# Layer 1 experts of a two-layer MetaFormer kernel: high and low parts one unit later, down groups one tile later, output two tiles later

## The chip, the cores and the metric

The kernel runs on one core of a Trainium2 chip. The core has a tensor engine (PE, matrix multiplication into PSUM), a vector engine (DVE), a scalar engine (ACT), a GpSimd engine (POOL) and a sync engine (SP), which here only issues transfers. Each engine works through its own instructions in order, and they wait for each other with semaphores. The metric is the device time of one execution in microseconds (us).

## The reference, cut to what matters

The model has two layers. Each adds a convolution block and then a mixture-of-experts feed-forward block to an activation of 16 x 64 x 28 x 28, that is 12,544 tokens of 64 channels. The change lies in the expert block of the second layer, layer 1: 8 experts, 682 hidden channels, and each token goes to its two best experts.

```python
t = layernorm(tokens)                      # 12544 x 64
p = softmax(t @ router_w.T); top 2, normalised
h1 = einsum('nc,ehc->neh', t, w1)          # up, w1: 8 x 682 x 64
h3 = einsum('nc,ehc->neh', t, w3)          # up, w3
h  = silu(h1) * h3
y  = einsum('neh,ech->nec', h, w2)         # down
out = einsum('ne,nec->nc', gates, y)       # sum over the two experts of a token
```

Only the two chosen experts of a token are computed.

## The kernel before, in words

**Tiles.** A router writes each token twice into a table in DRAM that is sorted by expert. The expert stage of layer 1 reads that table in 56 tiles of 512 rows, and every tile belongs to one expert. A tile is loaded by SP into one of four buffers (a ring, so tile i uses buffer v = i % 4): a transposing transfer for the tokens, one for the row numbers, one for the expert's down weights. The hidden channels are cut into six chunks of up to 128, and two chunks make a unit, so a tile has three units, p = 0, 1, 2. Most instructions work on a whole unit, 128 partitions x 1024 elements. Numbers are kept to nearly float32 by splitting them into a high and a low float16 part, and each product is made from both.

**One unit.** These helpers in `wide_experts` each wait for their inputs with semaphores:

- `up(i, v, p, w, e)` on PE (L912): the matmuls of unit p with w1 (w = 0) or w3 (w = 1), four of them, or two for (2, 1). They go into three PSUM areas `duo`, which are reused round and round: up(0,1) and up(1,0) wait for `hidden` of unit 2 of the tile before, up(1,1) for silu(0), up(2,0) for hidden(0), up(2,1) for silu(1).
- `silu(i, v, p)` on ACT (L1283): from PSUM into `SILW`.
- `hidden(i, v, p)` on DVE (L1879; unit 2 in two instructions, L1882 and L1885): product of silu with the second up result. It waits until the low parts of the same unit of the tile before are done, because it overwrites what they read.
- `high(i, v, p)` on ACT (L1289): the float16 high part, after `hidden` and after the `down` of the same unit one tile earlier.
- the low part, float32 minus high part, in `low_wide` (L334): on DVE for half of unit 0, all of unit 1 and the short tail of unit 2, and on POOL for the other half of unit 0 and the first half of unit 2. Both wait for `high` alone.
- `down(i, v, p)` on PE (L932): 16 matmuls of 128 columns (12 for unit 2), after the low parts of the unit from both engines. Ahead of one of its calls in each tile PE reads the number of the next tile's expert from memory into a register (`expert(i + 1)`).

After down(2), `output` on ACT (L1295) and `join` on DVE (L1866) make the tile's result, and join raises `y_ready`. POOL's `scatter` (L605) then writes the tile out with four indirect transfers, two at a time, to rows whose numbers DVE has put into `DIS` with `route_words` (L1860). `route_words` of tile i overwrites the numbers of tile i-4 and so waits until that tile's transfers have landed. SP loads tile i after `y_ready` of tile i-4.

**Order.** The order on each engine is written by hand, and the stage runs in loops of four tiles. Before the change, in tile i:

- PE: up(0,0), up(0,1), down(1) of i-1, up(1,0), up(1,1), down(2) of i-1, up(2,0), up(2,1), down(0) of i.
- ACT: high(2) of i-1, silu(0), high(0), silu(1), output of i-1, silu(2), high(1).
- DVE: low(2) of i-1, hidden(0), route_words, low(0), hidden(1), join of i-1, hidden(2), low(1).
- POOL: low(2) of i-1, half a scatter of i-2, low(0), the other half of that scatter.

After the 56 tiles the rest of the scatters runs, SP loads the scattered rows back, and they are weighted and added to the activation.

Of the kernel before, what the change touches and what calls it, by code (L numbers as in the profile page):

```python
# [95 lines left out]
def program(nc, x_in, d, out):  # L96
    ctx = ExitStack()
    with ctx:
# [5 lines left out]
        def sem(name):  # L104
            if name not in sems:
                sems[name] = ctx.enter_context(nc.semaphore(name))
            return sems[name]
# [215 lines left out]
        def low_wide(eng, i, p, part):  # L323
            l = L1
            if part == "tail":
                out, s = slice(0, l.tail), slice(l.gap, l.gap + l.tail)
                cols = slice(l.S, 2 * l.S)
                high, dst = HHW[p][s, cols], HHW[p][out, cols]
            else:
                s = slice(0, P)  # L330
                cols = {"both": slice(0, 2 * l.S), "first": slice(0, l.S), "second": slice(l.S, 2 * l.S)}[part]
                high, dst = HHW[p][s, cols], HLOW[p][s, cols]
            eng.wait_ge(sem("hidden_high"), unit_event(i, p))
            return eng.tensor_tensor(dst, HIDW[p][s, cols], high, ALU.subtract)  # L334
# [189 lines left out]
        def _(pool):  # L524
# [46 lines left out]
            for l in LAYERS:  # L571
                t = l.tag
                if l is L1:
                    with pool.Fori(0, NCT) as t_:
                        pool.wait_ge(sem("norm_centered"), NCT + t_ + 1)
                        pool.tensor_tensor(B[:, col(t_)], A[:, col(t_)], A[:, col(t_)], ALU.mult)\
                            .then_inc(sem("norm_squared"), 1)


                def dispatch(c, piece, k):  # L580
                    for n in piece_tiles(c, piece):
                        pool.indirect_dma_start(scr[t], bass.IndirectOffsetOnAxis(ap=IDX[:, k, n:n + 1], axis=0),  # L582
                                                ROWS[:, n, :], None).then_inc(sem(f"{t}_dispatched{piece}"), 16)

                for c in range(len(CHUNKS)):
                    pool.wait_ge(sem("rows_tagged"), chunk_events(l, c))
                    pool.wait_ge(sem("slots_found"), TOPK * chunk_events(l, c) - 1)
                    for piece in range(2):
                        dispatch(c, piece, 0)
                    pool.wait_ge(sem("slots_found"), TOPK * chunk_events(l, c))  # L590
                    for piece in range(2):

                        r = piece_tiles(c, piece)
                        n = slice(r.start, r.stop)
                        pool.wait_ge(sem(f"{t}_dispatched{piece}"), dispatched(c, piece, 0))
                        link(pool.tensor_copy(ROWS[:, n, C:C + 1].rearrange("p t o -> p (t o)"), ROUTE[:, 1, n]))
                        dispatch(c, piece, 1)

                parts = max(len(l.pool_lows), 1)

                def scatter(i, v, part):
                    pool.wait_ge(sem("y_ready"), tile_event(l, i + 1))
                    settle(pool)
                    for q in range(part * l.QS // parts, (part + 1) * l.QS // parts):
                        pool.indirect_dma_start(ybuf[t], bass.IndirectOffsetOnAxis(ap=DI[t][v][:, q:q + 1], axis=0),  # L605
                                                YG[t][v][:, q, :], None, bounds_check=TOPK * TOKENS - 1, oob_is_err=False)\
                            .then_inc(sem(f"{t}_scattered{v}"), 16)

                def tile(i, v):

                    for n in range(parts):
                        if l.pool_lows:
                            low_part(pool, l, i, v, l.pool_lows[n])
                        back = 1 if n == parts - 1 else 2
                        if not isinstance(i, int) or i >= back:
                            scatter(i - back, (v - back) % l.ring, (n + 1) % parts)

                def wide_tile(i, v):

                    if not isinstance(i, int) or i >= 1:  # L620
                        low_wide(pool, i - 1, 2, "first").then_inc(sem("pool_low"), 1)
                    if not isinstance(i, int) or i >= 2:
                        scatter(i - 2, (v - 2) % l.ring, 0)
                    low_wide(pool, i, 0, "second").then_inc(sem("pool_low"), 1)
                    if not isinstance(i, int) or i >= 2:
                        scatter(i - 2, (v - 2) % l.ring, 1)

                one = tile if l is L0 else wide_tile
                for v in range(l.ring):
                    one(v, v)  # L630
                with pool.Fori(1, l.turns) as turn:
                    for v in range(l.ring):
                        one(turn * l.ring + v, v)
                for i in range(l.turns * l.ring, l.tiles):
                    one(i, i % l.ring)
                if l is L1:
                    low_wide(pool, l.tiles - 1, 2, "first").then_inc(sem("pool_low"), 1)
                    scatter(l.tiles - 2, (l.tiles - 2) % l.ring, 0)
                for part in range(1, parts):
                    scatter(l.tiles - 2, (l.tiles - 2) % l.ring, part)  # L640
                for part in range(parts):
                    scatter(l.tiles - 1, (l.tiles - 1) % l.ring, part)

                for n, groups in enumerate(YPIECES):
                    pool.wait_ge(sem(f"y_loaded{n}"), 32 * nth(l))
                    for a, b in groups:
                        pool.tensor_tensor(by_token(B, a, b), by_token(B, a, b), gates(1, a, b), ALU.mult)\  # L647
                            .then_inc(sem("y1_gated"), 1)
# [3 lines left out]
        def _(pe):  # L652
# [235 lines left out]
            def wide_experts():  # L888
                l = L1
# [50 lines left out]
                def tile(i, v, e, following):  # L940

                    upcoming = None
                    back = None if isinstance(i, int) and i == 0 else (i - 1, (v - 1) % l.ring)
                    up(i, v, 0, 0, e)
                    up(i, v, 0, 1, e)
                    if back:
                        down(*back, 1)
                    up(i, v, 1, 0, e)
                    up(i, v, 1, 1, e)
                    if back:  # L950
                        down(*back, 2)
                    up(i, v, 2, 0, e)
                    up(i, v, 2, 1, e)
                    if following:
                        upcoming = expert(i + 1)
                    down(i, v, 0)
                    return upcoming

                def some_tiles(i, n):
# [8 lines left out]
                    some_tiles(turn * l.ring, l.ring)  # L968
                peeled = (l.turns - 1) * l.ring
                some_tiles(peeled, l.tiles - peeled)  # L970
                for p in (1, 2):
                    down(l.tiles - 1, (l.tiles - 1) % l.ring, p)

            def experts(l):
# [122 lines left out]
        def _(act):  # L1097
# [177 lines left out]
            def wide_experts():  # L1275
                l = L1
# [18 lines left out]
                    act.activation(YG[t][v], down_out(l, v)[:, :, 0, :], ACT.Copy, scale=SCL[:, 13:14]).then_inc(sem("y_high"), 1)  # L1295

                def tile(i, v):
                    back = None if isinstance(i, int) and i == 0 else (i - 1, (v - 1) % l.ring)
                    if back:
                        high(*back, 2)  # L1300
                    silu(i, v, 0)
                    high(i, v, 0)
                    silu(i, v, 1)
                    if back:
                        output(*back)
                    silu(i, v, 2)
                    high(i, v, 1)

# [7 lines left out]
                    tile(i, i % l.ring)  # L1316
                end = l.tiles - 1, (l.tiles - 1) % l.ring
                high(*end, 2)
                output(*end)

            def experts(l):
# [68 lines left out]
        def _(dve):  # L1390
# [461 lines left out]
            def wide_experts():  # L1852
# [35 lines left out]
                def low(i, p):  # L1888
                    low_wide(dve, i, p, ("first", "both", "tail")[p]).then_inc(sem("hidden_low"), 1)

                def tile(i, v):
                    back = None if isinstance(i, int) and i == 0 else (i - 1, (v - 1) % l.ring)
                    if back:
                        low(back[0], 2)
                    hidden(i, v, 0)
                    route_words(i, v)
                    low(i, 0)
                    hidden(i, v, 1)
                    if back:
                        join(*back)  # L1900
                    hidden(i, v, 2)
                    low(i, 1)

# [7 lines left out]
                    tile(i, i % l.ring)  # L1911
                end = l.tiles - 1, (l.tiles - 1) % l.ring
                low(end[0], 2)
                join(*end)

            def experts(l):
# [129 lines left out]
```

## Time and profile before

| what | value |
|---|---|
| time, median of 3 runs | 1688.09 us (1686.91 to 1689.6) |
| time of the profiled execution | 1688.76 us |
| span of its profile, first to last instruction | 1687.0 us |
| layer 1 expert stage in it | from 1097.1 us to about 1646 us |
| busy in the 50 us from 1300 us on | PE 41.79, DVE 42.13, ACT 33.87, POOL 37.02 us |
| granted clock of PE in those 50 us | 1.00, that is 2.4 GHz |

The profile is of one execution. A line of the timeline begins with the start in us, counted from the first instruction, and the duration in us; then come engine, source line, operation, the buffer written, an arrow, the buffers read, and the number of instructions merged into the line. In brackets stand the idle time of the engine just before it and what ended that. PEld is the weight load that goes ahead of matmuls and overlaps them. A line of the kernel can be that of a helper: L334 is every low part, of DVE or POOL. Busy time is an average; what a change in a stage is worth follows from which wait ends last there.

### The profile page before, as it was taken

The numbers are of one execution on the slowest core, as the hardware profiler recorded it, in microseconds if no ns is written. First come the engines' busy times: TensorE is split into PE (matmuls) and PEld (weight loads), VectorE is DVE, ScalarE is ACT, GpSimd is POOL, SyncE is SP. The second block draws the span as 40 slices with busy tenths as digits, with TensorE's granted clock in tenths as the row PEclk, the third lists the DMA queues.
The fourth block names the chain that finished last, engine by engine and source line by source line (L and its number), as shares of the span: only waits on it lengthen the run. The fifth ranks groups of instructions, "written<-read, shape, count | busy, mean of one in ns | idle before, by whom it ended". The sixth has DMA issues, their size and how long they took to land.

```text
span 1687.0 us, 27568 instructions
## 1 busy us (share of the span) xinstructions
PE 1001.7 (59%) x6672; PEld 610.7 (36%) x6673; DVE 1000.4 (59%) x1773; ACT 707.9 (42%) x1093; POOL 1090.3 (65%) x1061
## 2 busy tenths in 40 slices
PE   6784532200567777639746222088888888888865
PEld 1342421200343343336544222044444444444434
DVE  5767567510444444438555461078888888888865
ACT  2322221300555555501222143066667666676750
POOL 5001777777577777763277787647777777777774
PEclk9896555555655555569755555599999999999997
DMA  4000000310222222150000521112121211112108
GB/s 85 4 0 4 25 25 26 86 32 26 56 69 63 63 65 63 44 153 0 7 26 27 105 72 45 28 40 45 43 51 43 53 45 47 49 44 52 45 15 229
DMA packets 178202, 84.41 MB, mean 50 GB/s; under 512 B 110670, under 2 KB 162955, under 8 KB 178156
## 3 DMA queue, kind: packets, MB, share of 16 engines
q1 hardware_dynamic: 150972, 57.43, 14.7%
q0 software_dynamic: 26944, 25.97, 5.1%
q10 hardware_dynamic: 240, 0.44, 0.1%
q8 instruction: 23, 0.38, 0.1%
q14 instruction: 23, 0.19, 0.0%
HBM read 30.07 MB, written 33.33 MB: 38 GB/s over the span
## 4 chain that ended last, share of the span: by engine, by line
POOL 41%; issue 35%; PE 10%; DVE 6%; DMA 4%; SPq 1%; POOLq 1%; ACT 1%; DVEq 0%; ACTq 0%
POOL rows_ffn L582 21%; POOL y_ffn L605 20%; PE bank L758 5%; DMA y_ffn<-A,DIS 2%; DMA B<-y_ffn 1%; PE bank L1068 1%; SPq L510 1%; PE bank L677 1%; PE bank L683 1%; PE bank L728 1%; PE bank L720 1%; POOL A L334 0%; DVE A L1996 0%; POOLq L605 0%; DVE STATS L1434 0%
## 5 line engine op out<-in xcount | busy, mean ns | idle before, releaser
L582 POOL DMA_INDIRECT rows_ffn<-ROWS,IDX x392 | 399.1, 1018 | 287.8 <-DVE IDX L1682 166.5
L605 POOL DMA_INDIRECT y_ffn<-A,DIS x450 | 458.7, 1019 | 137.4 <-issue 102.4
L912 PE MATMUL bank<-RINS,WSTK 128*128 128x512 f16 x1232 | 314.0, 382 | 127.5 <-DMA IDS<-rows_ffn 69.3
L1289 ACT ACTIVATE A<-B 128x1024 f16<-128x1024 f32 x168 | 177.6, 1057 | 167.3 <-DVE B L1879 123.0
L334 DVE TENSOR_TENSOR A<-B,A 128x512 f16<-128x512 f32 x168 | 197.6, 1176 | 63.2 <-ACT A L1289 59.6
L334 POOL TENSOR_TENSOR A<-B,A 128x512 f16<-128x512 f32 x112 | 156.8, 1400 | 107.4 <-ACT A L1289 107.4
L912 PEld LDWEIGHTS bank<-RINS,WSTK 128*128 x1232 | 113.7, 97 | 262.7 <-issue 187.4
L1879 DVE SCALAR_TENSOR_TENSOR B<-bank,SCL,B 128x1024 f32<-128x1024 f32 x112 | 143.8, 1284 | 99.3 <-ACT B L1283 97.5
L932 PE MATMUL bank<-FB,A 128*128 128x128 f16 (+1 forms) x2464 | 167.2, 220 | 34.7 <-POOL A L334 23.6
L1283 ACT ACTIVATE B<-bank,SCL 128x1024 f32<-128x1024 f32 x168 | 185.2, 1103 | 0.0
L932 PEld LDWEIGHTS bank<-FB,A 128*128 128x128 f16 (+1 forms) x2464 | 144.0, 98 | 95.6 <-POOL A L334 40.4
L997 PE MATMUL bank<-XS,WSTK 128*128 128x256 f16 x452 | 114.1, 405 | 49.7 <-DVE A L1939 44.9
L986 PE MATMUL bank<-ident,RINS 128*128 128x128 f16 x226 | 42.0, 287 | 121.8 <-DMA RINS<-rows_ffn 89.7
L1939 DVE SCALAR_TENSOR_TENSOR A<-bank,FB,A 128x256 f32<-128x256 f32 x113 | 54.6, 484 | 98.6 <-ACT A L1335 91.2
L1327 ACT ACTIVATE XS<-bank 128x256 f16<-128x256 f16 x113 | 43.4, 384 | 143.0 <-PE bank L986 141.6
L1922 DVE TENSOR_SCALAR DIS<-RINS 128x2 uint32<-128x2 int32 x113 | 19.1, 169 | 118.4 <-DMA y_ffn<-A,DIS 118.4
L997 PEld LDWEIGHTS bank<-XS,WSTK 128*128 x452 | 52.4, 117 | 85.3 <-issue 73.9
L758 PE MATMUL bank<-PAD,CW 128*128 (+1 forms) x432 | 78.9, 344 | 6.3 <-ACT PAD L1158 6.3
L986 PEld LDWEIGHTS bank<-ident,RINS 128*128 128x128 f16 x226 | 17.1, 109 | 166.4 <-issue 125.0
L1013 PE MATMUL bank<-FB,A 128*128 128x128 f16 x452 | 68.5, 304 | 5.2 <-DVE A L1928 5.0
L785 PE MATMUL bank<-X,ones_mean 128*128 128x512 f32 (+1 forms) x52 | 44.0, 978 | 41.7 <-DVE X L1580 41.0
L1068 PE MATMUL bank<-ident,A 128*128 128x128 f32 x196 | 36.5, 297 | 49.4 <-POOL B L647 42.3
(255 smaller groups left out, 1604.3 us busy)
## 6 DMA issues: line engine op xcount, KB each, us to landing
FB<-RES SPq DMA_DIRECT2D x56, 192.0 KB, 2.2
RINS<-rows_ffn SPq DMA_DIRECT2D x113, 65.0 KB
y_ffn<-A,DIS POOLq DMA_INDIRECT x450, 2.2
rows_ffn<-ROWS,IDX POOLq DMA_INDIRECT x392, 2.2
A<-y_ffn SPq DMA_DIRECT2D x10, 512.0 KB, 7.5
B<-y_ffn SPq DMA_DIRECT2D x10, 512.0 KB, 7.4
FB<-RES SPq DMA_DIRECT2D x113, 33.5 KB
X<-in_x SPq DMA_DIRECT2D x8, 392.0 KB, 9.3
```

What stands on the lines that cost most here:

```text
L334: return eng.tensor_tensor(dst, HIDW[p][s, cols], high, ALU.subtract)
L582: pool.indirect_dma_start(scr[t], bass.IndirectOffsetOnAxis(ap=IDX[:, k, n:n + 1], axis=0), ROWS[:, n, :], None).then_inc(sem(f"{t}_dispat ...
L605: pool.indirect_dma_start(ybuf[t], bass.IndirectOffsetOnAxis(ap=DI[t][v][:, q:q + 1], axis=0), YG[t][v][:, q, :], None, bounds_check=TOPK ...
L758: m = pe.matmul(ps[bank + u][:, 0:CT], CW[i][:, t, :], PAD[:, bass.ds(j, 1), u * ROWSH + ky:u * ROWSH + ky + ROWSH, kx:kx + W] .rearrange( ...
L912: m = pe.matmul(duo[places[p, w]][:, h * l.S:(h + 1) * l.S], WSTK[:, bass.ds(e * l.stk + (2 * n + part) * P, P)], XSW[v], start=(part == 0 ...
L932: m = pe.matmul(ps[6 + v % 2][:, q * P:(q + 1) * P], part[p][0:r, at], w, start=(k == 0 and q == 0 and part is HHW), stop=last, skip_group ...
L986: m = pe.transpose(XT[u][:, q * P:(q + 1) * P], RIN[t][v][:, q, 0:C].bitcast(F16), ident16[:, :])
L997: m = pe.matmul(ps[1 + 2 * w + parity(u, k)][0:l.sizes[k], 0:l.S], WSTK[:, bass.ds(e * l.stk + ((w * l.K + k) * 2 + part) * l.R, l.sizes[k])],
L1013: m = pe.matmul(ps[5 + u][:, q * P:(q + 1) * P], part[b][0:r, q * P:(q + 1) * P], w, start=(k == 0 and q == 0 and part is HH), stop=(k == ...
L1283: act.activation(SILW[b], duo[(0, 2, 1)[p]], ACT.Silu, scale=SCL[:, 11:12]).then_inc(sem("silu"), 1)
L1289: act.activation(HHW[p], HIDW[p], ACT.Copy).then_inc(sem("hidden_high"), 1)
L1879: dve.scalar_tensor_tensor(HIDW[p], src, SCL[:, 12:13], SILW[b], ALU.mult, ALU.mult)\
```

## The change

It reorders the four engines' work within layer 1's expert stage and changes no instruction of it. Every `high` moves behind the next unit's `silu`, and DVE's `low` behind the next unit's `hidden`. All three `down` groups of a tile now run in the next tile. `output` and `join` come two tiles after their tile, `scatter` three. The new order in tile i:

- PE: up(0,0), up(0,1), down(0) of i-1, up(1,0), up(1,1), down(1) of i-1, up(2,0), up(2,1), down(2) of i-1.
- ACT: silu(0), high(2) of i-1, silu(1), high(0), output of i-2, silu(2), high(1).
- DVE: hidden(0), low(2) of i-1, route_words, hidden(1), low(0), join of i-2, hidden(2), low(1).
- POOL: low(2) of i-1, half a scatter of i-3, low(0), the other half of that scatter.

```diff
@@ POOL, wide_tile
                     if not isinstance(i, int) or i >= 1:
                         low_wide(pool, i - 1, 2, "first").then_inc(sem("pool_low"), 1)
-                    if not isinstance(i, int) or i >= 2:
-                        scatter(i - 2, (v - 2) % l.ring, 0)
+                    if not isinstance(i, int) or i >= 3:
+                        scatter(i - 3, (v - 3) % l.ring, 0)
                     low_wide(pool, i, 0, "second").then_inc(sem("pool_low"), 1)
-                    if not isinstance(i, int) or i >= 2:
-                        scatter(i - 2, (v - 2) % l.ring, 1)
+                    if not isinstance(i, int) or i >= 3:
+                        scatter(i - 3, (v - 3) % l.ring, 1)
...
                     low_wide(pool, l.tiles - 1, 2, "first").then_inc(sem("pool_low"), 1)
+                    for part in range(parts):
+                        scatter(l.tiles - 3, (l.tiles - 3) % l.ring, part)
                     scatter(l.tiles - 2, (l.tiles - 2) % l.ring, 0)
@@ PE, tile
                     up(i, v, 0, 1, e)
                     if back:
-                        down(*back, 1)
+                        down(*back, 0)
                     up(i, v, 1, 0, e)
                     up(i, v, 1, 1, e)
                     if back:
-                        down(*back, 2)
+                        down(*back, 1)
                     up(i, v, 2, 0, e)
                     up(i, v, 2, 1, e)
                     if following:
                         upcoming = expert(i + 1)
-                    down(i, v, 0)
+                    if back:
+                        down(*back, 2)
                     return upcoming
...
-                for p in (1, 2):
+                for p in range(l.units):
                     down(l.tiles - 1, (l.tiles - 1) % l.ring, p)
@@ ACT, tile
-                    back = None if isinstance(i, int) and i == 0 else (i - 1, (v - 1) % l.ring)
-                    if back:
-                        high(*back, 2)
                     silu(i, v, 0)
+                    if not isinstance(i, int) or i >= 1:
+                        high(i - 1, (v - 1) % l.ring, 2)
+                    silu(i, v, 1)
                     high(i, v, 0)
-                    silu(i, v, 1)
-                    if back:
-                        output(*back)
+                    if not isinstance(i, int) or i >= 2:
+                        output(i - 2, (v - 2) % l.ring)
                     silu(i, v, 2)
                     high(i, v, 1)
...
                 high(*end, 2)
+                output(end[0] - 1, (end[1] - 1) % l.ring)
                 output(*end)
@@ DVE, tile
-                    back = None if isinstance(i, int) and i == 0 else (i - 1, (v - 1) % l.ring)
-                    if back:
-                        low(back[0], 2)
                     hidden(i, v, 0)
+                    if not isinstance(i, int) or i >= 1:
+                        low(i - 1, 2)
                     route_words(i, v)
+                    hidden(i, v, 1)
                     low(i, 0)
-                    hidden(i, v, 1)
-                    if back:
-                        join(*back)
+                    if not isinstance(i, int) or i >= 2:
+                        join(i - 2, (v - 2) % l.ring)
                     hidden(i, v, 2)
                     low(i, 1)
...
                 low(end[0], 2)
+                join(end[0] - 1, (end[1] - 1) % l.ring)
                 join(*end)
```

## Rows read from the trace of the kernel before

**Rows 1.** Waits, 1150 to 1600 us: us in total, times, longest

```profile
ACT A L1289 <- DVE B L1879: 105.7, 59, 2.2
DVE A L334 <- ACT A L1289: 50.1, 47, 1.1
```

**Rows 2.** Timeline of one tile, PE, DVE, ACT and POOL

```profile
1120.19 1.28 DVE L1879 SCALAR_TENSOR_TENSOR B<-bank,SCL,B 128x1024 f32<-128x1024 f32 x1
...
1121.51 1.06 ACT L1289 ACTIVATE A<-B 128x1024 f16<-128x1024 f32 x1 [2.13 <-DVE B L1879]
...
1122.47 1.10 ACT L1283 ACTIVATE B<-bank,SCL 128x1024 f32<-128x1024 f32 x1
1122.60 0.69 DVE L334 TENSOR_TENSOR A<-B,A 128x512 f16<-128x512 f32 x1 [1.05 <-ACT A L1289]
1122.65 1.66 POOL L334 TENSOR_TENSOR A<-B,A 128x512 f16<-128x512 f32 x1 [0.32 <-ACT A L1289]
...
1123.66 1.28 DVE L1879 SCALAR_TENSOR_TENSOR B<-bank,SCL,B 128x1024 f32<-128x1024 f32 x1 [0.36 <-ACT B L1283]
...
1124.57 0.91 PEld L932 LDWEIGHTS bank<-FB,A 128*128 128x128 f16 x16 [0.66 <-issue]
...
1124.86 0.47 DVE L1866 SCALAR_TENSOR_TENSOR A<-bank,SCL,A 128x256 f32<-128x256 f32 x1
...
1125.25 0.74 DVE L1882 SCALAR_TENSOR_TENSOR B<-bank,SCL,B 128x512 f32<-128x512 f32 x1
...
1126.01 0.76 DVE L1885 SCALAR_TENSOR_TENSOR B<-bank,SCL,B 42x512 f32<-42x512 f32 x1
1126.79 2.85 DVE L334 TENSOR_TENSOR A<-B,A 128x1024 f16<-128x1024 f32 x2
1126.80 1.06 ACT L1289 ACTIVATE A<-B 128x1024 f16<-128x1024 f32 x1 [0.76 <-DVE B L1885]
...
1126.90 1.03 PE L912 MATMUL bank<-RINS,WSTK 128*128 128x512 f16 x4 [0.38 <-DVE B L1885]
...
1127.94 1.16 POOL L334 TENSOR_TENSOR A<-B,A 128x512 f16<-128x512 f32 x1 [1.21 <-ACT A L1289]
...
1128.08 1.07 PE L932 MATMUL bank<-FB,A 128*128 128x128 f16 x16
...
1128.98 1.89 PE L912 MATMUL bank<-RINS,WSTK 128*128 128x512 f16 x8
1129.25 1.26 POOL L605 DMA_INDIRECT y_ffn<-A,DIS  x1 [0.16 <-issue]
...
1130.71 0.84 PE L932 MATMUL bank<-FB,A 128*128 128x128 f16 x12
```

**Rows 3.** Groups by line and shape, 1150 to 1600 us: busy us, mean ns

```profile
L334 DVE TENSOR_TENSOR A<-B,A 128x1024 f16<-128x1024 f32 x47 | 57.6, 1226 | 1.5
```

**Rows 4.** All instructions of line 1885: ns min/median/max, first and last start

```profile
L1885 DVE SCALAR_TENSOR_TENSOR B<-bank,SCL,B x56: 756/757/758, 1107.0 to 1632.3; 42x512 f32<-42x512 f32 x56
```

**Rows 5.** Timeline of the dispatch ahead of the stage, DVE and POOL

```profile
989.02 6.02 DVE L1832 TENSOR_TENSOR B<-B,SCP 128x5632 f32<-128x5632 f32 x1
989.17 6.70 POOL L582 DMA_INDIRECT rows_ffn<-ROWS,IDX  x1 [0.30 <-issue]
...
999.97 0.96 POOL L582 DMA_INDIRECT rows_ffn<-ROWS,IDX  x1 [0.30 <-issue]
1000.68 0.89 DVE L1842 TENSOR_TENSOR FB<-B,FB 128x704 f16<-128x704 f32 x1 [2.72 <-ACT FB L1260]
...
1023.09 0.22 POOL L596 COPY ROWS<-ROUTE 128x11 int32<-128x11 int32 x1
```

**Rows 6.** Timeline, POOL's last scatter transfer of the stage

```profile
1645.74 0.97 POOL L605 DMA_INDIRECT y_ffn<-A,DIS  x1 [0.30 <-issue]
```

**Rows 7.** All instructions of line 605: landing times of the scatter transfers

```profile
DMA to landing us min/median/max: 2.1/2.2/4.0
```

**Rows 8.** The page's costliest groups: layer 0's route words, and their waits

```profile
L1922 DVE TENSOR_SCALAR DIS<-RINS 128x2 uint32<-128x2 int32 x113 | 19.1, 169 | 118.4 <-DMA y_ffn<-A,DIS 118.4
```

## The prediction

> **What bounds the kernel now.** I read the list of waits over the expert stage first. Its longest entries are ACT's high waiting for DVE's hidden (105.7 us over 450 us) and DVE's low waiting for ACT's high (50.1 us) [rows 1]: two engines hand one unit to and fro. The timeline of one tile shows where. DVE ends hidden(0) at 1121.47 (1120.19 + 1.28), ACT makes high(0) at 1121.51, and DVE stands idle 1.05 us before low(0). ACT's silu(1) is queued behind high(0), so hidden(1) starts only at 1123.66, after another 0.36 us of idleness. From there DVE runs without a gap: join, hidden(2), low(1), low(2), until 1129.64 (1126.79 + 2.85) [rows 2]. So a tile is a chain of DVE work with one detour over ACT, 9.45 us in this tile. The mean comes from line 1885, once per tile: first start 1107.0, last 1632.3, 525.3 us for 55 steps, or 9.55 us a tile [rows 4]. The 0.1 us on top are loop turns.
>
> **What the change removes.** The instructions are the same; only the place of the waits moves. high(0) is no longer between silu(0) and silu(1) on the path to hidden(1), and low(0) follows hidden(1), by which time high(0) is made. Both idle stretches of DVE go: 1.05 + 0.36 = 1.41 us [rows 2]. DVE alone would then allow some 8.1 us. The question is what is late next.
>
> **What sets the tile afterwards.** I lay the new order out by hand, with time 0 at the end of hidden(2) of tile i-1 and all durations from [rows 2]. The hops between engines there: DVE to PE 0.13 (1126.77 to 1126.90), ACT to DVE 0.09 (1123.57 to 1123.66), DVE to ACT 0.03 (1126.77 to 1126.80). PE to ACT is not among them; its bounds are 0.03 and 0.13, and I take 0.05, nearer the hop into ACT.
>
> PE first. up(0,1) needs that hidden(2) and starts at 0.13. Eight such matmuls run 1.73 before the next group starts (1128.98 to 1130.71), so four take 0.86. down(0) of i-1 takes 0.90 (1128.08 to 1128.98), up(1,0) and up(1,1) 1.73, down(1) 0.90, and up(2,0) has its result after 1.03 (1126.90's row). The inputs of both downs have been ready for long, so nothing interrupts: 0.13 + 0.86 + 0.90 + 1.73 + 0.90 + 1.03 = 5.55. silu(2): 5.60 to 6.70. hidden(2) starts at 6.79 and its two parts end after 0.76 + 0.76, at 8.31. That closes the circle: **8.31 us a tile**, a loop through PE, ACT and DVE in place of DVE's row of work.
>
> The others must fit into it. ACT: silu(1) starts at 2.97 (up(1,0) at 1.89 + 1.03 + 0.05); with high(0) and output it ends by 2.97 + 1.10 + 1.06 + 0.47 = 5.60, just as silu(2) can start. DVE: low(1) takes 1.23 alone [rows 3], hidden(0) starts near 1.3 (up(0,1) has its result at 1.16), low(2) at 2.5, hidden(1) at 4.16 (silu(1) ends 4.07), low(0) 1.20 later at 5.36, join after it, done at 6.45. That leaves 0.34 before hidden(2) at 6.79. SP's loads go out one tile later and keep about two tiles of lead.
>
> **The shared port.** DVE's and POOL's low parts shut each other out. At 1122.60 DVE's low(0) starts 0.05 ahead and keeps its 0.69, while POOL's takes 1.66; at 1127.94 POOL starts first and keeps 1.16, and DVE's low(2) ends 0.54 after POOL's [rows 2]. A scatter transfer is held in the same way at its start: one that began at 989.17 behind a DVE instruction of 6.02 us ended at 995.87, 0.83 after it [rows 5]. So I follow POOL. PE's read of the next expert now stands ahead of down(2) of i-1; today it stands in front of down(0), where the weight loader idles 0.66 [rows 2]. With it up(0,0) of the next tile has its result near 8.0, silu(0) starts, high(2) ends at 1.7 of the next tile, and POOL's low(2) runs 1.80 to 2.95. DVE's low(2) waits for that and ends at 3.5; POOL's first transfer ends at 3.5 + 0.83 = 4.33, the second at 5.60. POOL goes from a transfer to a computation without a gap (the copy at 1023.09 has no idle time) [rows 5], so its low(0) comes at 5.61. DVE's low(0) came at 5.36 and goes first; POOL's ends near 7.1. The fourth transfer is due at 8.5, when low(1) (8.33 to 9.56) has the port, and ends at 10.39. This puts POOL's next low(2) at 2.08 and its low(0) at 5.9, so DVE keeps the lead: the order is stable, and POOL's holds hurt nobody. I call this **DVE first**.
>
> The Trainium skill (SBUF — State Buffer, section on two separate sides) says of this pair that whichever of the two engines starts first "gets the pair for the whole instruction". For the low parts the trace agrees, with 1.66 against 1.16; for a transfer it would speak against the change, see the rivals.
>
> **The ends.** Until POOL has scatters (three tiles) it is free earlier, so its low(0) starts first, which costs up to 0.6 us a tile; the first tile itself is shorter: together +1 us. After the last low(2), POOL has twelve transfers to issue instead of eight, 1.27 each (0.97 + 0.30 [rows 6]): +5.1 us, all on the path, because the load of the scattered rows waits for every one. POOL also comes to that low(2) some 0.9 us later: +0.9.
>
> **Sum.** 55 x (9.55 - 8.31) = 68.2. The profiled execution took 1688.76 us, 0.7 above the median: 1688.8 - 68.2 + 1 + 5.1 + 0.9 = 1627.6. Against the median that is 1627. I say **1628**.
>
> **Rivals.** *POOL first.* POOL's low(0) gets the port ahead of DVE's in every tile. high(0) ends near 5.02, so POOL could start at 5.1; it must only have finished its two transfers 0.25 us earlier than in my layout. Then DVE's low(0) waits to about 6.4, ends 0.54 later, join follows in 0.39, and hidden(2) starts near 7.4 instead of 6.79. The tile is 8.9, a gain of 55 x 0.65 = 36, less 5: 1658. For it: the margin is small, and the first tiles begin so. Once there, hidden(2) is later relative to silu(0), so POOL's low(2) starts at 1.2 and its transfers are done earlier, which feeds the order. Against it: at every turn of the loops, PE's part is late by some tenths, and one late start of POOL tips it into the other order, which holds itself with more margin. Mixtures lie between.
>
> *The route words wait for landings*, the rival on the slower side. A scatter now ends one tile later, and route_words must have its landing. In layer 0 this wait is 118.4 us over 113 tiles, all of that line's idleness [rows 8]. Transfers land after 2.2 us, 4.0 at most [rows 7]. My last transfer ends at 2.08 of the tile in which route_words is due at 3.8; landing 1.2 after its end (2.2 less 0.97), it is there at 3.3, so 0.5 is left. At 4.0 each time, route_words would come at 5.1, hidden(1) at 5.3 and hidden(2) near 7.6: 9.1 a tile, still a gain. The loss begins where landing takes some 2.2 us longer than the median, about 4.5; at 4.7 the tile is 9.8 and the kernel 1688.8 + 14 + 6 = 1709. The longest landing speaks against it.
>
> *A transfer that holds the port to its end.* In the settled order the second transfer ends near 5.9. If it held the port all its length, DVE's low(0), due at 5.36, would wait 0.54, 0.2 more than the slack: 8.5 a tile, 1628 + 55 x 0.2 = 1639. Against it: 0.89 us at 1000.68, a DVE instruction begun inside the transfer of 999.97, is no longer than its size asks, and that transfer kept its 0.96 [rows 5]. This is how the skill's rule would read for a transfer.
>
> *POOL as the bound.* Its own work is 2 x (1.16 + 0.16 + 0.97 + 0.30 + 0.97) = 7.1. If all three DVE low parts held it for their whole length (0.69 + 0.69 + 1.23, of which a transfer feels all but 0.1), it would need near 9.4 a tile: 1688.8 - 8 + 6 = 1687, no change. The layout has 1.2 of holds and almost 1 us of slack ahead of the last.
>
> **Chances and range.** DVE first 0.58; POOL first or mostly so 0.28; the held transfer 0.02; landings 0.05; POOL as the bound 0.03; 0.04 for what I have not seen. The forecast's own range is 1618 to 1640: the hop from PE to ACT moves it by -1 to +4 us; neighbours on DVE overlap by 0.08 where a start follows hidden(1) by 1.20 instead of 1.28 [rows 2], which may take 4 us off hidden(2); the small ends may be 2 less; tiles in the other order, or the held transfer, add up to 12. With POOL first at its upper end, 8.95 a tile, 1688.8 - 33 + 6 = 1662, and a few us of margin, the range is 1616 to 1666. A measurement of this kernel tells about 0.2%, 3.4 us. Faster: 0.58 + 0.28 + 0.02 and most of the unseen, 0.91; same 0.04; slower 0.05.
>
> **What would show it.** Line 1885 once every 8.3 us. No ACT wait on line 1879 of more than a few tenths; DVE's low(0) without an idle gap in front; PE idle mainly before up(0,1), on line 1885, near 0.5 us a tile. POOL's low(0) longer than 1.16 and DVE's 0.69 if DVE goes first; the other way round, DVE's near 1.6 and 8.9 us a tile, if POOL does. Transfers of 1.9 us behind low(1). The stretch from the last low(2) to the last scatter 5 us longer. The prediction is wrong if DVE waits in front of line 1860 on landings, or if hidden(2) waits for something other than silu(2).

## The result, and the profile after

The changed kernel takes 1648.16 us (median of 4 runs, 1645.53 to 1650.72) against 1688.21 us before: ratio 0.9763, 95% interval 0.9745 to 0.9780. That is faster, inside the range, and 20 us above the forecast. The profiled execution took 1650.72 us with a span of 1648.4 us, against 1688.76 and 1687.0.

Line 1885 of before is line 1888 of after. All its instructions (ns min/median/max, first and last start):

```profile
L1888 DVE SCALAR_TENSOR_TENSOR B<-bank,SCL,B x56: 756/757/758, 1106.7 to 1589.0; 42x512 f32<-42x512 f32 x56
```

That is 482.3 us for 55 steps, 8.77 a tile against 9.55 [rows 4]: 43 us less. The span lost only 38.6. Twelve transfers follow the last low part instead of eight, and from the start of that low part to the start of the last transfer it is 15.63 us (1590.98 to 1606.61) against 11.49, so the longer end gives back 4.1. These are the first and last rows of that end, in the timeline of POOL after:

```profile
1590.98 1.15 POOL L334 TENSOR_TENSOR A<-B,A 128x512 f16<-128x512 f32 x1 [0.86 <-ACT A L1292]
...
1606.61 0.97 POOL L605 DMA_INDIRECT y_ffn<-A,DIS  x1 [0.30 <-issue]
```

The waits of after, 1150 to 1570 us (us in total, times, longest), show another loop than before:

```profile
ACT B L1286 <- PE bank L914: 94.5, 48, 3.5
...
PE bank L914 <- DVE B L1888: 66.0, 48, 2.2
POOL A L334 <- ACT A L1292: 61.6, 93, 1.8
```

ACT's 105.7 us of waiting for hidden(0) and DVE's 50.1 us for high [rows 1] are gone, as they were meant to be. Now PE waits 1.4 us in each tile for hidden(2), and ACT for up(1,0). One tile after, all engines but SP:

```profile
1213.23 0.76 DVE L1888 SCALAR_TENSOR_TENSOR B<-bank,SCL,B 42x512 f32<-42x512 f32 x1
...
1214.13 1.03 PE L914 MATMUL bank<-RINS,WSTK 128*128 128x512 f16 x4 [1.34 <-DVE B L1888]
...
1215.17 1.15 POOL L334 TENSOR_TENSOR A<-B,A 128x512 f16<-128x512 f32 x1 [0.86 <-ACT A L1292]
...
1217.04 1.11 ACT L1286 ACTIVATE B<-bank,SCL 128x1024 f32<-128x1024 f32 x1 [1.96 <-PE bank L914]
...
1217.78 0.97 POOL L605 DMA_INDIRECT y_ffn<-A,DIS  x1 [0.30 <-issue]
1218.05 1.05 ACT L1292 ACTIVATE A<-B 128x1024 f16<-128x1024 f32 x1
1218.24 1.28 DVE L1882 SCALAR_TENSOR_TENSOR B<-bank,SCL,B 128x1024 f32<-128x1024 f32 x1 [0.73 <-PE bank L914]
...
1219.18 1.16 POOL L334 TENSOR_TENSOR A<-B,A 128x512 f16<-128x512 f32 x1 [0.43 <-ACT A L1292]
1219.45 1.44 DVE L334 TENSOR_TENSOR A<-B,A 128x512 f16<-128x512 f32 x1
1219.58 1.11 ACT L1286 ACTIVATE B<-bank,SCL 128x1024 f32<-128x1024 f32 x1
...
1220.81 0.47 DVE L1869 SCALAR_TENSOR_TENSOR A<-bank,SCL,A 128x256 f32<-128x256 f32 x1
1221.21 0.73 DVE L1885 SCALAR_TENSOR_TENSOR B<-bank,SCL,B 128x512 f32<-128x512 f32 x1
1221.96 0.76 DVE L1888 SCALAR_TENSOR_TENSOR B<-bank,SCL,B 42x512 f32<-42x512 f32 x1
```

In this tile POOL is idle for 0.43 us, waits for high(0), and starts low(0) at 1219.18, 0.27 ahead of DVE's. DVE's takes 1.44 instead of 0.69, so hidden(2) starts at 1221.21, though silu(2) was done at 1220.69 (1219.58 + 1.11). This is the rival "POOL first". DVE's low(0) is held in every one of the 56 tiles: the shortest takes 1.34. In 54 of them POOL's low(0) also starts first. In the other two DVE starts 0.55 and 0.61 us ahead and is held all the same, for longer (2.29 and 2.34). This is the first of them:

```profile
1190.42 0.97 POOL L605 DMA_INDIRECT y_ffn<-A,DIS  x1 [0.30 <-issue]
1190.86 2.29 DVE L334 TENSOR_TENSOR A<-B,A 128x512 f16<-128x512 f32 x1
...
1191.41 1.17 POOL L334 TENSOR_TENSOR A<-B,A 128x512 f16<-128x512 f32 x1
```

### The profile page after: what moved, and what is told of

Read it like the earlier page. It is cut to its first block, busy times and chain, and to the rows that moved or that the text cites. A ratio compares the mean times of both kernels' runs of the same rounds, so it can differ in the third digit from the quotient of the medians.

```text
span 1648.4 us, 27569 instructions
## 1 busy us (share of the span) xinstructions
PE 970.4 (59%) x6672; PEld 617.4 (37%) x6673; DVE 993.8 (60%) x1773; ACT 712.1 (43%) x1093; POOL 1060.3 (64%) x1061
## 4 chain that ended last, share of the span: by engine, by line
POOL 30%; PE 29%; issue 18%; DVE 7%; ACT 7%; DMA 4%; SPq 2%; POOLq 0%; DVEq 0%; ACTq 0%
POOL rows_ffn L582 24%; PE bank L914 13%; POOL y_ffn L605 6%; PE bank L934 6%; PE bank L760 5%; ACT B L1286 4%; ACT A L1292 2%; DMA y_ffn<-A,DIS 2%; SPq L510 1%; DMA B<-y_ffn 1%; DVE B L1888 1%; PE bank L679 1%; PE bank L1071 1%; PE bank L685 1%; PE bank L693 1%
## 5 line engine op out<-in xcount | busy, mean ns | idle before, releaser
L914 PE MATMUL bank<-RINS,WSTK 128*128 128x512 f16 x1232 | 306.3, 383 | 144.6 <-DVE B L1888 75.1
L334 DVE TENSOR_TENSOR A<-B,A 128x512 f16<-128x512 f32 x168 | 189.6, 1129 | 3.5
L334 POOL TENSOR_TENSOR A<-B,A 128x512 f16<-128x512 f32 x112 | 129.2, 1153 | 96.0 <-ACT A L1292 95.9
L934 PEld LDWEIGHTS bank<-FB,A 128*128 128x128 f16 (+1 forms) x2464 | 153.6, 99 | 42.0 <-issue 3.1
L1000 PE MATMUL bank<-XS,WSTK 128*128 128x256 f16 x452 | 112.3, 399 | 50.1 <-DVE A L1942 45.3
```

The lines of the kernel that those rows point to most:

```text
L914: m = pe.matmul(duo[places[p, w]][:, h * l.S:(h + 1) * l.S], WSTK[:, bass.ds(e * l.stk + (2 * n + part) * P, P)], XSW[v], start=(part == 0 ...
L934: m = pe.matmul(ps[6 + v % 2][:, q * P:(q + 1) * P], part[p][0:r, at], w, start=(k == 0 and q == 0 and part is HHW), stop=last, skip_group ...
L1000: m = pe.matmul(ps[1 + 2 * w + parity(u, k)][0:l.sizes[k], 0:l.S], WSTK[:, bass.ds(e * l.stk + ((w * l.K + k) * 2 + part) * l.R, l.sizes[k])],
```

## The experiments

All ratios are against the kernel before. "Per tile" is the mean from that kernel's line of hidden(2), first to last start over 55.

| kernel | median us | ratio, 95% interval | us per tile |
|---|---|---|---|
| before | 1688.2 | 1 | 9.55 |
| after | 1648.2 | 0.9763 (0.9745 to 0.9780) | 8.77 |
| DVE first, by a wait | 1631.8 | 0.9664 (0.9645 to 0.9684) | 8.42 |
| whole scatter ahead of low(0) | 1635.9 | 0.9687 (0.9671 to 0.9703) | 8.48 |
| order of high and low alone | 1684.7 | 0.9972 (0.9961 to 0.9982) | 9.45 |
| down groups and output alone | 1693.3 | 1.0024 (1.0014 to 1.0034) | 9.54 |
| the wait in the first four tiles alone | 1651.4 | 0.9786 (0.9760 to 0.9812) | 8.83 |
| POOL's low(0) waits for hidden(1) | 1633.9 | 0.9666 (0.9649 to 0.9683) | 8.41 |
| the wait, and half a scatter earlier | 1627.5 | 0.9642 (0.9615 to 0.9670) | 8.40 |
| that, and down(1) behind up(2,1) | 1620.3 | 0.9606 (0.9580 to 0.9632) | 8.25 |

### Is it the port? DVE first by a wait

```diff
@@ POOL, wide_tile of after
+                    pool.wait_ge(sem("hidden_low"), unit_lows(i, 0))
                     low_wide(pool, i, 0, "second").then_inc(sem("pool_low"), 1)
```

> The changed kernel with one wait added: POOL's low(0) also waits for DVE's low(0) of the same tile, so DVE always gets the port first. If DVE's low(0), 1.44 us instead of 0.69 behind POOL's, is what holds the changed kernel at 8.77 us a tile, the tile falls to where silu(2) sets hidden(2), 8.3 to 8.45, and the time to 1648 - 55 x 0.35 = 1629 us (1625 to 1634). If the hold is hidden and the later start of hidden(1) or another hop sets the tile, the time stays at 1645 to 1650; if POOL's later low(0) is missed by down(0) of the next tile, it rises.

It took 1631.8 us and 8.42 a tile. POOL does the same work and waits more, and the kernel gains another 16 us. One tile of it:

```profile
1208.57 0.76 DVE L1889 SCALAR_TENSOR_TENSOR B<-bank,SCL,B 42x512 f32<-42x512 f32 x1
...
1211.44 1.17 POOL L334 TENSOR_TENSOR A<-B,A 128x512 f16<-128x512 f32 x1
...
1213.85 1.46 PE L915 MATMUL bank<-RINS,WSTK 128*128 128x512 f16 x6
...
1214.35 0.97 POOL L605 DMA_INDIRECT y_ffn<-A,DIS  x1 [0.30 <-issue]
1214.78 0.68 DVE L334 TENSOR_TENSOR A<-B,A 128x512 f16<-128x512 f32 x1
1214.91 1.11 ACT L1287 ACTIVATE B<-bank,SCL 128x1024 f32<-128x1024 f32 x1
...
1215.54 1.16 POOL L334 TENSOR_TENSOR A<-B,A 128x512 f16<-128x512 f32 x1 [0.23 <-DVE A L334]
...
1216.20 0.75 DVE L1886 SCALAR_TENSOR_TENSOR B<-bank,SCL,B 128x512 f32<-128x512 f32 x1 [0.35 <-issue]
...
1218.15 1.67 POOL L605 DMA_INDIRECT y_ffn<-A,DIS  x1 [0.30 <-issue]
```

Counted from the end of hidden(2) at 1209.33, these are the times of the layout in the prediction: POOL's low(2) at 2.11 (2.08 there), up(2,0) at 4.52 (4.52), DVE's low(0) at 5.45 (5.36), silu(2) at 5.58 (5.60), the long transfer behind low(1). hidden(2) starts at 6.87 instead of 6.79, and that is the rest: the hop from silu(2) to it is 0.18 (1216.02 to 1216.20), where the layout had 0.09.

### The same without a wait: the whole scatter ahead of low(0)

```diff
                     if not isinstance(i, int) or i >= 3:
                         scatter(i - 3, (v - 3) % l.ring, 0)
-                    low_wide(pool, i, 0, "second").then_inc(sem("pool_low"), 1)
                     if not isinstance(i, int) or i >= 3:
                         scatter(i - 3, (v - 3) % l.ring, 1)
+                    low_wide(pool, i, 0, "second").then_inc(sem("pool_low"), 1)
```

> The changed kernel with POOL's order low(2), whole scatter, low(0): no wait is added, but POOL's low(0) comes some 2.6 us later and can't start ahead of DVE's. By the theory of the port the tile is again 8.3 to 8.45 and the time 1629 us (1625 to 1635), DVE's low(0) 0.69. By the theory that something else sets the tile it stays at 1645 to 1650. If the late low(0), due near 8.8 of the tile, now makes DVE's low(1) or PE's down(0) wait, the tile is near 8.7 and nothing is won.

It took 1635.9 us and 8.48 a tile; from the fourth tile on, where the transfers begin, DVE's low(0) takes 0.68. Two edits that have nothing in common but POOL's later low(0) give nearly the same gain, so the hold at the port is what kept the changed kernel from it.

### Each half of the change alone

Only ACT's and DVE's order of high and low, on the kernel before:

```diff
@@ ACT, tile of before; DVE's tile in the same way
-                    if back:
-                        high(*back, 2)
                     silu(i, v, 0)
-                    high(i, v, 0)
+                    if back:
+                        high(*back, 2)
                     silu(i, v, 1)
+                    high(i, v, 0)
```

> The kernel before with ACT's and DVE's new order of high and low alone: down groups, output, join and scatter stay where they were. One theory: down(1) of the tile before now stands behind up(0,1) with its input made only at 1.25 + 0.13, so PE is 0.4 us late in each tile, the tile is near 9.15, and with the shorter end (4 transfers less) the time is 1688 - 55 x 0.4 = 1666 us (1659 to 1673). Rival: the order of high and low is the whole change, the tile is 8.77 as in the changed kernel and the time 1644 us, 4 less than that.

Both theories missed: 1684.7 us, 9.45 a tile, hardly a gain. The waits of this kernel, 1150 to 1570 us, name the place:

```profile
PEld bank L932 <- POOL A L334: 121.2, 89, 2.6
...
PE bank L932 <- POOL A L334: 50.2, 44, 2.2
...
PE bank L932 <- DVE A L334: 27.3, 45, 0.6
```

With low(0) later, down(0), which here still closes its own tile, waits 1.1 us for POOL's low(0), and up(0,0) of the next tile is queued behind it. The 0.6 us per tile of waiting for DVE is that of down(1) and down(2). I had counted only the first of these.

The rest of the change, with the old order of high and low on ACT and DVE:

```diff
@@ ACT, tile of after; DVE's tile in the same way
-                    silu(i, v, 0)
                     if not isinstance(i, int) or i >= 1:
                         high(i - 1, (v - 1) % l.ring, 2)
-                    silu(i, v, 1)
+                    silu(i, v, 0)
                     high(i, v, 0)
+                    silu(i, v, 1)
```

> The changed kernel with ACT's and DVE's old order of high and low: only the down groups run one tile later, output, join and scatter as in the change. By the theory that the detour of hidden(0) over high(0) set the tile, nothing is won in it, 9.5 us, and the longer end costs 4: 1692 us (1687 to 1697). Rival: the down groups in the way of the up groups set it, and the time falls below 1675.

1693.3 us and 9.54 a tile, as expected: the tile is as long as before and the end longer. The two halves are worth -0.3% and +0.2% alone, and -2.4% together.

### Does the start decide? The wait in the first four tiles alone

```diff
+                    if isinstance(i, int):
+                        pool.wait_ge(sem("hidden_low"), unit_lows(i, 0))
                     low_wide(pool, i, 0, "second").then_inc(sem("pool_low"), 1)
```

> The changed kernel with POOL's extra wait for DVE's low(0) in the first four tiles alone; the other 52 run the changed kernel's own code. If both orders at the port hold themselves and the start decides, all 56 tiles keep DVE first: 8.4 us a tile, 1632 us (1628 to 1636), with transfers of 1.6 us behind low(1). If only POOL first holds itself, the kernel falls back within a few tiles: 8.75 a tile, 1646 to 1650. If loop turns throw it to and fro, something between.

It fell back at once: DVE's low(0) took 0.68 in the four tiles with the wait and 2.19 in the next, and it was held in all others too; 1651.4 us. The rows of that first tile without the wait, timeline of POOL, DVE and ACT:

```profile
1134.66 1.05 ACT L1294 ACTIVATE A<-B 128x1024 f16<-128x1024 f32 x1
...
1135.62 0.97 POOL L605 DMA_INDIRECT y_ffn<-A,DIS  x1 [0.31 <-issue]
1136.16 2.19 DVE L334 TENSOR_TENSOR A<-B,A 128x512 f16<-128x512 f32 x1
...
1136.61 1.18 POOL L334 TENSOR_TENSOR A<-B,A 128x512 f16<-128x512 f32 x1
```

This is close to my layout: counted from the end of hidden(2) at 1130.61, DVE begins low(0) at 5.55 and POOL at 6.00, where the settled layout had 5.36 and 5.9. POOL is still at its second transfer when DVE begins, 0.45 ahead. Yet DVE ends at 1138.35, 0.56 after POOL, and POOL's instruction is not longer than usual. Its wait, for high(0), had been over since 1135.71, before DVE began.

### What takes the port: POOL's low(0) waits for hidden(1)

```diff
+                    pool.wait_ge(sem("hidden"), unit_event(i, 1))
                     low_wide(pool, i, 0, "second").then_inc(sem("pool_low"), 1)
```

> The changed kernel with POOL's low(0) waiting for hidden(1) of the same tile instead of for DVE's low(0): its wait ends about 0.1 us after DVE's low(0) has begun, while POOL is still at its second transfer, which ends some 0.4 us later. Theory: POOL's computation takes the port when its waits are over, though it stands behind a transfer, and so DVE, begun earlier, was held in the run with the wait in the first four tiles alone. Here DVE begins before the wait is over, so it keeps 0.69 and the tile is 8.4, 1632 us (1628 to 1636). Rivals: a POOL computation takes the port from a DVE instruction that is already running, or the transfer in front of it holds DVE; then DVE's low(0) is again 1.8 to 2.2 us and the time 1646 or more.

1633.9 us, 8.41 a tile. The same three instructions and hidden(1), POOL and DVE of one tile:

```profile
1216.89 0.97 POOL L605 DMA_INDIRECT y_ffn<-A,DIS  x1 [0.30 <-issue]
...
1217.88 1.18 POOL L334 TENSOR_TENSOR A<-B,A 128x512 f16<-128x512 f32 x1
```

```profile
1216.12 1.28 DVE L1883 SCALAR_TENSOR_TENSOR B<-bank,SCL,B 128x1024 f32<-128x1024 f32 x1 [0.20 <-issue]
1217.32 0.68 DVE L334 TENSOR_TENSOR A<-B,A 128x512 f16<-128x512 f32 x1
```

Here DVE begins 0.43 into the transfer (0.54 above) and POOL's low(0) starts before DVE has ended (1217.88 against 1218.00). But now DVE is not held, in any of the 56 tiles. So neither the transfer in front nor a POOL instruction that starts later takes the port from DVE. What differs is when POOL's wait was over: before DVE's start in the run above, after it here (hidden(1) ended at 1217.40, 1216.12 + 1.28).

The theory was that POOL takes the port at the moment its wait is over. This run does not contradict it, but the run with the order of high and low alone does:

```profile
1207.18 1.05 ACT L1289 ACTIVATE A<-B 128x1024 f16<-128x1024 f32 x1
...
1208.56 0.97 POOL L605 DMA_INDIRECT y_ffn<-A,DIS  x1 [0.31 <-issue]
1208.69 0.68 DVE L334 TENSOR_TENSOR A<-B,A 128x512 f16<-128x512 f32 x1
...
1209.55 1.17 POOL L334 TENSOR_TENSOR A<-B,A 128x512 f16<-128x512 f32 x1
```

POOL's wait was over with high(0) at 1208.23, 0.46 before DVE began, and DVE was not held, here and in 50 more tiles of that run. The difference is that DVE began 0.13 into the transfer and not 0.38 to 0.54. The rows of all runs draw the line in between; the last section has the count.

### Two versions that go further

```diff
@@ POOL, on the kernel with the wait in every tile
                     if not isinstance(i, int) or i >= 3:
-                        scatter(i - 3, (v - 3) % l.ring, 0)
+                        scatter(i - 3, (v - 3) % l.ring, 1)
                     pool.wait_ge(sem("hidden_low"), unit_lows(i, 0))
                     low_wide(pool, i, 0, "second").then_inc(sem("pool_low"), 1)
-                    if not isinstance(i, int) or i >= 3:
-                        scatter(i - 3, (v - 3) % l.ring, 1)
+                    if not isinstance(i, int) or i >= 2:
+                        scatter(i - 2, (v - 2) % l.ring, 0)
...
-                    for part in range(parts):
-                        scatter(l.tiles - 3, (l.tiles - 3) % l.ring, part)
+                    scatter(l.tiles - 3, (l.tiles - 3) % l.ring, 1)
```

> The kernel with POOL's extra wait in every tile, and the first half of a scatter two tiles after its tile, behind low(0), the second half three after: 10 transfers instead of 12 after the last low(2). If the transfers at the end are all on the path, 2 x 1.27 = 2.5 us less than with the wait alone: 1629 us (1626 to 1632), the tile unchanged at 8.4. If POOL comes late to a transfer that waits for join, the tile grows.

1627.5 us with the tile at 8.40: of the size expected, though its interval overlaps that of the wait alone.

```diff
@@ PE, on top of that
-                    if back:
-                        down(*back, 1)
                     up(i, v, 2, 0, e)
                     up(i, v, 2, 1, e)
+                    if back:
+                        down(*back, 1)
```

> As the kernel with the half lag, and down(1) of the tile before behind up(2,1) instead of in front of up(2,0). If PE's row up(0,1), down(0), up(1,*), down(1), up(2,0) and then silu(2) sets hidden(2), the tile loses what down(1) took in front, up to 0.9 us, until the next bound: DVE's own row from hidden(1), or POOL with 7.1 us of work and about 1.2 of holds. I expect 8.1 to 8.3 a tile and 1616 to 1625 us. If PE's row is not what sets the tile, it stays at 8.4 and 1629.

1620.3 us, 8.25 a tile: the fastest kernel here, 0.9606 of before. The interval just overlaps that of the run before, but the shorter tile makes 55 x 0.15 = 8 us, and 7 were measured. PE's row did set the tile, but only 0.15 us could be had before the next bound. In the timeline of a tile POOL has no idle time left but the gaps of its transfers, and DVE's route words are held as low(0) was, while its low(2), 0.18 into the same transfer, is not:

```profile
1207.02 0.97 POOL L605 DMA_INDIRECT y_ffn<-A,DIS  x1 [0.30 <-issue]
1207.20 0.69 DVE L334 TENSOR_TENSOR A<-B,A 42x512 f16<-42x512 f32 x1
...
1207.92 1.31 DVE L1863 TENSOR_SCALAR DIS<-IDS 128x4 uint32<-128x4 int32 x1
1208.01 1.18 POOL L334 TENSOR_TENSOR A<-B,A 128x512 f16<-128x512 f32 x1
```

## Why the prediction was right, and where it missed

The time lies in the stated range because that was drawn wide enough for the rival "POOL first", which had a chance of 0.28. The order that the forecast was added up from, DVE first, did not come about, and 1648 lies outside the forecast's own range of 1618 to 1640. One of the prediction's own signs of being wrong came true: hidden(2) waits not for silu(2) but for DVE's low(0) and join.

- **What bounded the kernel, and what the change removes**: right. The detour of hidden(0) over high(0) is gone from the waits, and hidden(1) starts as soon as silu(1) and up(1,1) allow. The run with the order of high and low alone adds that the down groups had to move with it, which the prediction took for granted.
- **The loop through PE, ACT and DVE, 8.31 a tile**: right as a floor. With the wait that puts DVE first, most tiles take 8.40 (mean 8.42), and each step that was compared is within 0.1 us of the layout. PE's idle time before up(0,1) was mis-sized: 1.4 us a tile, and still 1.0 with DVE first, against "near 0.5".
- **The shared port**: this step failed. The prediction had "DVE's low(0) came at 5.36 and goes first" and called that order stable, with POOL first as a rival at 1658. POOL got the port in all 56 tiles. The first tiles began so, as the prediction said, and nothing tipped it afterwards. The claim that one late start of POOL would tip the order is refuted by the two tiles of the changed kernel in which DVE started first, and by the run with the wait in the first four tiles: it brought POOL as late as in the settled layout, and POOL still got the port. The layout's times were right to 0.2 us; the rule for who wins was not. DVE's lead of 0.25 to 0.54 us was too short, as leads up to 0.61 lost. Price: 8.77 instead of 8.42 a tile, 55 x 0.35 = 19 us.
- **POOL first, 8.9 a tile**: the right rival, but its tile was 0.2 too long. Its steady tiles are 8.72: DVE's low(0) ends at 6.90 (6.94 by the prediction), hidden(2) follows 0.32 later instead of 0.39, and the prediction had rounded its sum of 7.33 up to 7.4.
- **The ends**: sized at 7 us together, measured about 4. The four more transfers cost 5.1, but a gap of 1.26 us among the transfers of before is down to the usual 0.30; POOL came to its last low part as early as before, 1.9 us after the start of the last row of hidden(2).
- **Route words waiting for landings, a transfer holding the port, POOL as the bound**: none occurred. The list of waits of after has no wait for a landing, and the run in which POOL's low(0) waits for hidden(1) shows DVE beginning inside a transfer unhindered.

By terms: 1627.6 expected for the profiled execution, + 19 for the port, + 6 for the tile that takes 8.42 instead of 8.31 with DVE first, - 3 for the ends: 1650 against 1650.72.

The Trainium skill (SBUF — State Buffer, section on two separate sides) gives the pair to whichever "starts first". By the starts that the profile lists, the rows of 1136.16 and 1136.61 contradict it, and the measurement decides; it would agree if POOL's start were counted some 0.6 to 0.7 us earlier, as in the last section.

## What to carry to other kernels

When a reorder removes the waits between two engines, lay the next loop out instruction by instruction, and look at every resource that two engines share inside it: here the loop was right to a tenth, and the shared port cost 16 of the 56 us that DVE first gains. If the order at such a resource matters, do not leave it to timing, as starting first in the profile was not enough: one wait on the engine that is not on the path was worth 16 us. Parts of a reorder that look separate may be worth nothing alone, so measure them together before giving one up.

## What the runs showed of the hardware

When a POOL low part stands next behind one of POOL's indirect transfers, with its own wait over, DVE can be shut out of the port before that low part starts in the profile. These are the DVE low parts and route words of the expert stage that began inside such a transfer, in all runs but the one with the wait for hidden(1):

- All 44 that began 0.38 us or more after the start of the transfer were held: 9 low parts, and 35 route words of the fastest kernel. Such a low(0) that began 0.45 us ahead of POOL took 2.19 instead of 0.68, and route words that began 0.09 us ahead took 1.31 instead of 0.17.
- None of the 104 that began 0.27 us or less after it was held, all of them low parts.

By the starts in the profile, DVE lost with a lead of up to 0.61 us and won with 0.71 or more. In the run with the wait for hidden(1), whose wait ended after DVE's start, DVE kept 0.68 even where it began 0.43 us into the transfer. So POOL's low part takes the port neither when its wait ends nor when the profile shows it to start, but some 0.6 to 0.7 us before that start, if its wait is over by then. What POOL does at that moment was not observed.
